# Expert tokens gathered and turned by pairs of experts instead of one expert at a time

## The diff under test

The lists are no longer copied twice. The indices are put once into a zeroed strip; two products with every other column of the identity, accumulated in PSUM, place the even experts' indices at rows 0 to 38 and the odd experts' at rows 39 to 77 of one list of 78 per pair. The plain list, which the scatter at the end still uses, and the gates come from a transpose and two more accumulated products. One gather takes the 78 rows of a pair, one turn of four blocks of 78 columns turns them, one copy takes them out. The gathers wait for the pairs' list alone.

```diff
-    order = [("tokens", e) for e in range(PER_GROUP)]
+    order = [("tokens", 0), ("tokens", 1)]
...
+        pair_idx = sb("pair_idx", [2 * CAP, PAIRS], I32)
...
-        pick = bc_a[0:EXPERTS, 0:208].rearrange("p (k s) -> p k s", s=104)
+        picks = bc_a[0:EXPERTS, 0:288]
+        id_pick, gate_pick = picks[:, 0:3 * CAP], picks[:, 120:120 + 64 + 104]
...
-                for i in range(4):
-                    e = 4 * g + i
-                    b = 2 * (g % 2) + i // 2
+                for p in range(2):
+                    b = 2 * (g % 2) + p
                     pool.indirect_dma_start(
-                        out=TK[b][64 * (i % 2):64 * (i % 2) + CAP, :], out_offset=None, in_=xf_dram,
-                        in_offset=bass.IndirectOffsetOnAxis(ap=idx[:, e:e + 1], axis=0)).then_inc(gathered[b], 16)
+                        out=TK[b][0:2 * CAP, :], out_offset=None, in_=xf_dram,
+                        in_offset=bass.IndirectOffsetOnAxis(ap=pair_idx[:, 2 * g + p:2 * g + p + 1], axis=0)
+                    ).then_inc(gathered[b], 16)
...
-            pool.wait_ge(rows_free, ROW["topk_t"] + 1)
+            pool.wait_ge(pairs_ready, 1)
             for g in range(3):
                 gather(g)
+            pool.wait_ge(rows_free, ROW["topk_t"] + 1)
...
             o = open_row(ROW["topk_t"])
-            for k in range(2):
-                ins = pe.transpose(o[0:104, k * 32:k * 32 + 32], pick[:, k], ident[0:32, 0:32])
+            for j in range(2):
+                pe.matmul(o[0:2 * CAP, 0:PAIRS], id_pick[:, CAP * (1 - j):CAP * (1 - j) + 2 * CAP],
+                          ident[0:EXPERTS, j:EXPERTS:2], start=j == 0, stop=j == 1)
+            pe.transpose(o[0:CAP, 32:64], id_pick[:, CAP:2 * CAP], ident[0:EXPERTS, 0:EXPERTS])
+            for j in range(2):
+                ins = pe.matmul(o[0:104, 64:96], gate_pick[:, 64 * (1 - j):64 * (1 - j) + 104],
+                                ident[0:EXPERTS, 0:EXPERTS], start=j == 0, stop=j == 1)
             ins.then_inc(rows_full, 1)
...
-                for i in range(PER_GROUP):
-                    p, at = i // 2, 64 * (i % 2)
-                    if g == 0 and i:
-                        unread_products(1, COL["up"])
-                    pe.wait_ge(gathered[2 * (g % 2) + p], 32 * (g // 2 + 1))
-                    o = open_row(TOKEN_ROW[4 * g + i])
+                for p in range(2):
+                    if g == 0 and p:
+                        unread_products(2, COL["up"])
+                    pe.wait_ge(gathered[2 * (g % 2) + p], 16 * (g // 2 + 1))
+                    o = open_row(TOKEN_ROW[2 * g + p])
                     for c in range(C):
-                        ins = pe.transpose(o[:, c * CAP:c * CAP + CAP], TK[2 * (g % 2) + p][at:at + CAP, ch(c)],
-                                           ident[at:at + CAP, at:at + CAP])
+                        ins = pe.transpose(o[:, 2 * CAP * c:2 * CAP * (c + 1)], TK[2 * (g % 2) + p][0:2 * CAP, ch(c)],
+                                           ident[0:2 * CAP, 0:2 * CAP])
...
-            for j in range(2):
-                done(dve.tensor_copy(pick[:, 0, 64 * j:64 * j + 40], topi))
-                ins = dve.tensor_copy(pick[:, 1, 64 * j:64 * j + 40], topv)
-                if j == 0:
-                    done(ins)
-            ins.then_inc(pick_ready, 1)
+            done(dve.tensor_copy(id_pick[:, CAP:2 * CAP], topi[:, 0:CAP]))
+            dve.tensor_copy(gate_pick[:, 64:64 + CAP], topv[:, 0:CAP]).then_inc(pick_ready, 1)
             o = filled(ROW["topk_t"])
-            done(dve.tensor_copy(idx[:], o[0:CAP, 0:32]))
-            dve.tensor_copy(gates[0:104, :], o[0:104, 32:64]).then_inc(rows_free, 1)
+            dve.tensor_copy(pair_idx[:], o[0:2 * CAP, 0:PAIRS]).then_inc(pairs_ready, 1)
+            done(dve.tensor_copy(idx[:], o[0:CAP, 32:64]))
+            dve.tensor_copy(gates[0:104, :], o[0:104, 64:96]).then_inc(rows_free, 1)
...
-                for i in range(PER_GROUP):
-                    o = filled(TOKEN_ROW[4 * g + i])
-                    dve.tensor_copy(TKT[g % 2][:, :, i * CAP:i * CAP + CAP],
-                                    o[:, 0:C * CAP].rearrange("p (c s) -> p c s", s=CAP)).then_inc(rows_free, 1)
+                for p in range(2):
+                    o = filled(TOKEN_ROW[2 * g + p])
+                    dve.tensor_copy(TKT[g % 2][:, :, 2 * CAP * p:2 * CAP * (p + 1)],
+                                    o[:, 0:2 * C * CAP].rearrange("p (c s) -> p c s", s=2 * CAP)).then_inc(rows_free, 1)
```

More of the change, by code:

```diff
@@ L89 @@
                 ("slice_kw", 2), ("slice_o", 10), ("gin_t", 10), ("moe_t", 12), ("gate", 1), ("gate_t", 2),
-                ("topk_t", 1), ("expert", EXPERTS + PAIRS)])
+                ("topk_t", 1), ("expert", 2 * PAIRS)])
 COL = first_of([("k", 4), ("q", 4), ("kp", 2), ("qp", 2), ("w1", 4), ("w2", TILES),
@@ L145, in moe_rows @@
 def moe_rows():
-    order = [("tokens", e) for e in range(PER_GROUP)]
+    order = [("tokens", 0), ("tokens", 1)]
     for g in range(EXPERT_GROUPS):
         if g + 1 < EXPERT_GROUPS:
-            order += [("tokens", PER_GROUP * (g + 1) + i) for i in range(PER_GROUP)]
+            order += [("tokens", 2 * g + 2), ("tokens", 2 * g + 3)]
         order += [("out", 2 * g), ("out", 2 * g + 1)]
     at = {x: ROW["expert"] + n for n, x in enumerate(order)}
-    return [at["tokens", e] for e in range(EXPERTS)], [at["out", p] for p in range(PAIRS)]
+    return [at["tokens", p] for p in range(PAIRS)], [at["out", p] for p in range(PAIRS)]
 TOKEN_ROW, PAIR_ROW = moe_rows()
@@ L422, in build @@
         gexp_done, gate_ready = sem("gexp_done"), sem("gate_ready")
-        pick_zero, pick_ready = sem("pick_zero"), sem("pick_ready")
-        act_ones = sem("act_ones")
+        expert_const, pick_ready, pairs_ready = sem("expert_const"), sem("pick_ready"), sem("pairs_ready")
         spilled, xf_stored, base_stored = sem("spilled"), sem("xf_stored"), sem("base_stored")
@@ L788, in _ @@
             pool.wait_ge(rows_full, ROW["gin_t"] + TILES)
-            pool.memset(pick, 0.0).then_inc(pick_zero, 1)
+            pool.memset(picks, 0.0).then_inc(expert_const, 1)
             pool.wait_ge(rows_free, ROW["gate"] + 1)
-            pool.wait_ge(pick_zero, 1)
+            pool.wait_ge(expert_const, 1)
             for b in range(2):
-                pool.memset(ACTT[b][64:96, FT - 1], 1.0).then_inc(act_ones, 1)
-                pool.wait_ge(act_ones, b + 1)
+                pool.memset(ACTT[b][64:96, FT - 1], 1.0).then_inc(expert_const, 1)
+                pool.wait_ge(expert_const, b + 2)
             def gather(g):
                 if g >= 2:
-                    pool.wait_ge(rows_full, TOKEN_ROW[4 * (g - 2) + 3] + 1)
-                for i in range(4):
-                    e = 4 * g + i
-                    b = 2 * (g % 2) + i // 2
+                    pool.wait_ge(rows_full, TOKEN_ROW[2 * (g - 2) + 1] + 1)
+                for p in range(2):
+                    b = 2 * (g % 2) + p
                     pool.indirect_dma_start(
-                        out=TK[b][64 * (i % 2):64 * (i % 2) + CAP, :], out_offset=None, in_=xf_dram,
-                        in_offset=bass.IndirectOffsetOnAxis(ap=idx[:, e:e + 1], axis=0)).then_inc(gathered[b], 16)
+                        out=TK[b][0:2 * CAP, :], out_offset=None, in_=xf_dram,
+                        in_offset=bass.IndirectOffsetOnAxis(ap=pair_idx[:, 2 * g + p:2 * g + p + 1], axis=0)
+                    ).then_inc(gathered[b], 16)
             pool.wait_ge(xf_stored, 32)
             pool.wait_ge(base_stored, 32)
-            pool.wait_ge(rows_free, ROW["topk_t"] + 1)
+            pool.wait_ge(pairs_ready, 1)
             for g in range(3):
                 gather(g)
+            pool.wait_ge(rows_free, ROW["topk_t"] + 1)
             for g in range(EXPERT_GROUPS):
@@ L1051, in _ @@
             act.activation(lg_flat, lg_flat, ACT.Exp).then_inc(gexp_done, 1)
-            act.wait_ge(act_ones, 2)
+            act.wait_ge(expert_const, 3)
             for g in range(EXPERT_GROUPS):
@@ L1659, in _ @@
             for g in range(EXPERT_GROUPS):
-                pe.wait_ge(rows_free, TOKEN_ROW[4 * g + 3] + 1)
+                pe.wait_ge(rows_free, TOKEN_ROW[2 * g + 1] + 1)
                 for c in range(C):
@@ L2234, in _ @@
                     cur, other = other, cur
-            dve.wait_ge(pick_zero, 1)
-            for j in range(2):
-                done(dve.tensor_copy(pick[:, 0, 64 * j:64 * j + 40], topi))
-                ins = dve.tensor_copy(pick[:, 1, 64 * j:64 * j + 40], topv)
-                if j == 0:
-                    done(ins)
-            ins.then_inc(pick_ready, 1)
+            dve.wait_ge(expert_const, 1)
+            done(dve.tensor_copy(id_pick[:, CAP:2 * CAP], topi[:, 0:CAP]))
+            dve.tensor_copy(gate_pick[:, 64:64 + CAP], topv[:, 0:CAP]).then_inc(pick_ready, 1)
             o = filled(ROW["topk_t"])
-            done(dve.tensor_copy(idx[:], o[0:CAP, 0:32]))
```

(12 more changed lines are left out.)

## What the kernel has to compute

```python
k = min(int(bs * C_CAP) // E, bs)              # 1250 // 32 = 39
xf = x.reshape(bs, H)                          # 1250 x 512
Sm = jax.nn.softmax(xf @ W_router + b_router, axis=-1)
G_ek, idx_ek = jax.lax.top_k(Sm.T, k)          # 32 x 39 each
tok_g = xf[idx_ek].reshape(NUM_GROUPS, GROUP_SIZE, k, H)   # 8 groups of 4 experts
up = jnp.einsum('gjkh,ghf->gjkf', tok_g, W_up) + b_up[:, None, None, :]   # f: 1365
act = jax.nn.silu(up).reshape(E, k, D_FF)
Eout = jnp.einsum('ekf,efh->ekh', act, W_down) + b_down[:, None, :]
y = zeros.at[idx_ek.reshape(-1)].add((G_ek[..., None] * Eout).reshape(-1, H))
return x + y
```

## Where the time went without the edit

| | before |
|---|---|
| device time, median of 3 | 1577.39 us (1575.39 to 1579.48) |
| profiled execution, its own time | 1578.8 us |
| span of its trace | 1577.0 us |
| mean granted TensorE clock | 0.964 of full speed |
| TensorE products busy | 1441.9 us (91%) |
| VectorE, ScalarE, GpSimd busy | 671.9, 391.1, 448.4 us |
| moved by DMA | 178.90 MB, mean 113 GB/s |

### Its profile

The page is one execution under the profiler, slowest core; times in us unless marked ns, Lnnn a source line. Parts: engine busy times, 40 slices in busy tenths (PEclk is TensorE's granted clock), DMA queues, the critical chain, the costliest instruction groups (busy, mean ns, idle before and its releaser), DMA issues.

```text
span 1577.0 us, 18764 instructions
## 1 busy us (share of the span) xinstructions
PE 1441.9 (91%) x7181; PEld 963.4 (61%) x7181; DVE 671.9 (43%) x1269; ACT 391.1 (25%) x648; POOL 448.4 (28%) x448
## 2 busy tenths in 40 slices
PE   4999987999999799999999979999999689998986
PEld 2546744544777687666666535788776465554552
DVE  6522037789665424566665240633252741111110
ACT  2310002221412432545444324020162110000100
POOL 2300003002020310788888628020100122322111
PEclk9999998999999799999999999999999799999998
DMA  8000010031200230211110191011003939999995
GB/s 262 29 0 0 1 55 1 1 104 43 84 1 0 87 106 1 60 28 40 26 25 9 39 189 35 1 57 77 1 1 147 375 107 362 382 393 396 410 411 191
DMA packets 44302, 178.90 MB, mean 113 GB/s; under 512 B 6390, under 2 KB 6976, under 8 KB 42293
## 3 DMA queue, kind: packets, MB, share of 16 engines
q1 hardware_dynamic: 40141, 171.87, 30.5%
q0 software_dynamic: 3760, 5.48, 1.6%
q10 hardware_dynamic: 313, 0.35, 0.1%
HBM read 153.46 MB, written 21.66 MB: 111 GB/s over the span
## 4 chain that ended last, share of the span: by engine, by line
PE 77%; DVE 9%; DMA 8%; issue 2%; ACT 2%; POOL 1%; SPq 1%; DVEq 0%; POOLq 0%; ACTq 0%
PE psum L1690 8%; PE psum L1103 8%; PE psum L1094 7%; PE psum L1444 6%; PE psum L1125 4%; DMA arena<-in_w_down 4%; PE psum L1670 4%; PE psum L1430 3%; PE psum L1290 3%; PE psum L1535 3%; DMA arena<-in_w_in 3%; PE psum L1432 2%; PE psum L1244 2%; PE psum L1253 2%; PE psum L1308 2%; PE psum L1597 2%
## 5 line engine op out<-in xcount | busy, mean ns | idle before, releaser
L738 POOL TENSOR_TENSOR arena<-arena 125x420 f32<-125x420 f32 x192 | 178.3, 929 | 27.1
L1690 PE MATMUL psum<-arena 128*39 128x512 f32 (+1 forms) x704 | 157.7, 605 | 10.9 <-DMA arena<-in_w_down 8.5
L2038 DVE TENSOR_REDUCE neg_max<-psum 125x1 fp32r<-125x1250 f32 x80 | 116.8, 1460 | 100.9 <-PE psum L1398 53.3
L1002 ACT ACTIVATE arena<-psum 125x420 f32<-125x420 f32 x240 | 107.5, 522 | 124.9 <-PE psum L1432 124.9
L1690 PEld LDWEIGHTS psum<-arena 128*39 128x39 f32 (+1 forms) x704 | 51.6, 118 | 110.9 <-issue 109.9
L1094 PE MATMUL psum<-arena 128*128 128x512 f32 (+1 forms) x288 | 105.0, 527 | 4.7 <-DMA arena<-in_w_in 4.0
L1444 PE MATMUL psum<-arena 125*64 125x210 f32 x960 | 102.7, 350 | 0.0
L822 POOL DMA_INDIRECT out_x<-arena,idx x32 | 44.9, 1402 | 200.1 <-DMA out_x<-arena,idx 103.3
L1670 PEld LDWEIGHTS psum<-arena 128*128 128x128 f32 (+1 forms) x704 | 94.7, 189 | 7.9 <-issue 7.3
L1670 PE MATMUL psum<-arena 128*128 128x156 f32 (+1 forms) x704 | 96.8, 300 | 1.8 <-DMA arena<-in_w_up 1.4
L2266 DVE TENSOR_SCALAR arena<-psum,gates 39x512 f32<-39x512 f32 x32 | 24.0, 750 | 164.9 <-PE psum L1690 164.6
(11 more groups left out here) (402 smaller groups left out, 2478.7 us busy)
## 6 DMA issues: line engine op xcount, KB each, us to landing
arena<-in_w_down SPq DMA_DIRECT2D x96, 768.0 KB, 19.1
arena<-in_w_up SPq DMA_DIRECT2D x32, 682.5 KB, 19.2
arena<-in_w_down SPq DMA_DIRECT2D x32, 512.0 KB, 19.9
adj<-a_spill SPq DMA_DIRECT2D x1, 5468.8 KB
bc<-k_dram SPq DMA_DIRECT2D x16, 312.5 KB, 4.2
gw<-in_gw SPq DMA_DIRECT2D x2, 2048.0 KB, 9.2
arena<-in_wkqv SPq DMA_DIRECT2D x1, 3072.0 KB, 19.9
a_spill<-adj SPq DMA_DIRECT2D x1, 2843.8 KB
```

What stands on the lines that cost most here:

```text
L738: pool.tensor_tensor(SUMS[rnd % 2], SUMS[rnd % 2], PT[s % P_RING], ALU.add).then_inc(sum_added, 1)
L1002: act.activation(PT[s % P_RING], ring(step_entry(s))[:, 0:QW], ACT.Exp).then_inc(ring_done, 1)
L1690: ins = pe.matmul(o[64 * j:64 * j + CAP, :], ACTT[g % 2][0:w, f, at:at + CAP], DN[e % 5][0:w, f], start=f == 0, stop=f == FT - 1)
L2038: dve.tensor_reduce(neg_max[:, k:k + 1], max_bank[:, 0:N], AX.X, ALU.max, negate=True).then_inc(max_ready, 1)
```

## On the chip

Faster: a run takes 0.5% less time than it did.

The change made the kernel faster: 1569.76 us, the median of ten runs (1567.82 to 1572.39), against 1577.51 us of the kernel before in ten runs beside them. The ratio is 0.995, 95% interval 0.9936 to 0.9964, so some 7.8 us. The forecast was 1572.6 us with a range from 1570.0.

The account below looks back on a forecast made before the run. A serial chain from search to first expert product, then TensorE for four groups and mostly down-weight transfers, were taken to bound the end. Savings 3.3 + 0.8 + 0.7 = 4.8 us gave 1572.6 us, range 1570.0 to 1576.2.

Parts of the forecast that it names:

- the mechanism that was forecast: End of kernel: down-weight transfers start when the first group's products free buffers, so what the front gives is kept.
- The sum: Whole change: 3.3 us front, 0.8 us first group's gap and 0.7 us later groups make 4.8 us.
- The step that failed: First group's up products: first one 3.3 us earlier, near 1283.4 instead of 1286.71; no term for their length or clock.
- The front: From the search's last result to the first up product: fewer copies, gathers and turns bring that product 3.3 us earlier.
- The list: Ahead of the gathers: copies save 0.41 us, five products cost 0.35 more, indices go 0.2 earlier; gathers start 0.25 earlier.
- A gather of 78 rows: GpSimd's gathers: estimated at 1.2 to 1.8 us each, the second starting near 1279 and landing near 1282.2.
- The gap between up and down products: Turns between up and down products: 1.82 us falls to about 1.0 us; the first group's 0.8 us counts.
- Later groups: Groups after the first: savings mostly swallowed by the saturated weight transfers, with perhaps 0.7 us kept.
- The way in which the time was to end on the other side: Gather issue: 78 rows cost say 4 us each, second gather lands 3 us later, about 1580 us; slower had 0.07.

## Afterwards

### Why the time fell further than the prediction said

The main cause: the first group of experts finishes its up products and starts its down products 6.08 us earlier, so the first buffers of down weights are free and reloaded 6.07 us earlier (26.19 instead of 32.26 us after the search ended). From soon after that (13 us) the weight transfers fill the DMA engines at about 396 GB/s in both kernels, and they carry this shift to the end, which comes 8.11 us earlier in the trace; by the device times the gain is about 7.8 us (ratio 0.995, 0.9936 to 0.9964). The 6.08 us are 0.05 us of an earlier list, 2.04 us of fewer gathers, 1.73 us of fewer turns and copies at a higher clock, 1.40 us of faster up products and 0.86 us of a shorter gap behind them. With the change made for the first group alone the reload came 5.29 us and the end 6.48 us earlier. So the mechanism that was forecast held, and it is shown: a front that ends earlier frees the weight buffers earlier, and the end keeps this. The sum was too small, 4.8 us, and its range ended at 1570.0 us, a quarter of a microsecond above the measured 1569.76. To the 8.11 us of the trace some 3.3 us are missing: 1.40 us in the length of the up products, 0.52 us in the front, 0.06 us in the gap and 1.34 us behind the first reload.

- **The step that failed, a term put at nothing without a reason: TensorE's clock.** The prediction let the first up products begin earlier and gave them the same length. Before, the granted clock fell while rows were awaited and turned (TensorE idle 1.27 us ahead of the first turn and in smaller gaps after), to 0.50 just before the up products and 0.56 in their first 3.3 us, and the 88 products took 13.33 us. The next group's 88 took 11.93 us, and both numbers were in the trace of before. After the change two turns instead of four follow closely on the unread products, the clock stays at 1.00, and the products take 11.93 us: 1.40 us that the sum did not have. With them it would have been 6.2 us and 1571.2 us, inside the range. Two runs show that this is the clock: the kernel before with three more unread products (products that only keep TensorE busy), so that TensorE had no idle time ahead of the first turn, kept the clock at 1.00, took 11.93 us with all its gathers unchanged, and ended 3.33 us earlier after the search; the kernel after with seven unread products fewer idled 3.22 us, fell to 0.50, took 13.82 us and ended 3.23 us later. That holds for the traces, one execution of each kernel; by device times the first gained 1.1 us, not clear of noise, and the second lost 2.1 us. How often the clock falls in other executions of the kernel before is not shown. The Trainium skill, page "TensorE: Matmul & The Clock Gate", section "What's actually happening", says that a gate sets the array's clock by how busy the engine has recently been, to half or full rate and nothing between. These traces agree: windows that lie on one side of a step read 0.50 or 1.00.
- **The front was forecast 3.3 us shorter and was 3.82 us shorter.** The list was expected to let the gathers start 0.25 us earlier; they start 0.05 us earlier, since the five small products took 0.58 us more than the two, and not 0.35, which is more than the 0.41 us of the two saved copies; 0.22 us less between the products and the first gather leaves 0.05 us. A gather of 78 rows was put at 1.2 to 1.8 us to issue and took 1.09 and 0.96 us, against 1.05 and 0.91 us for 39 rows: twice the rows cost about 0.05 us more. With two issues instead of four ahead of it, the turn of the second pair begins 2.09 us earlier, of which 0.05 us is the earlier start. The remaining 1.73 us lie behind it: one turn and one copy (1.06 us to the first up product) instead of two turns, unread products at half clock and a copy (2.79 us). In this stretch, too, the clock has a part: keeping it up in the kernel before brought the first up product 1.07 us forward.
- **The gap between up and down products was forecast 0.8 us shorter and was 0.86 us shorter** (1.75 to 0.89 us in the first group). The two turns run one behind the other (0.70 us) without waiting for a copy; what is waited for now is ScalarE's last activation (0.35 us).
- **Later groups were forecast to keep 0.7 us of theirs.** From the first reload to the end the kernel after is 2.04 us shorter, 1.34 us more than forecast. Part is probably theirs: over the traces of six kernels (before, after, two with the change in some groups only, two with another count of unread products) that stretch took 262.0 to 262.4 us with later groups by pairs and 262.8 to 264.0 us by expert, on average 1.2 us apart, where the six later gaps, some 0.86 us each, would add to some 5 us. Most is swallowed by the transfers, as forecast. But kernels that turn the later groups in the same way also differed by up to 1.2 us there, and what sets that was not found, so the size of their share stays open.
- **The way in which the time was to end on the other side**, issues of 4 us for 78 rows, did not come about: they took 0.96 to 1.09 us.

The Trainium skill, page "DMA: Bandwidth & Descriptors", section "Anatomy of one DMA — SWDGE (gpsimd) path", puts a transfer that GpSimd issues at a fixed 2.0 us plus its bytes at 436 GB/s, and the fixed part mostly into completion. An estimate from it is 2.2 us for 39 rows and 2.4 us for 78, 0.2 us apart. The traces agree that twice the rows cost far less than a second gather, with other numbers: the median from issue to landing, 1270 to 1345 us, is 2.7 us for 39 rows and 3.2 us for 78, 0.5 us apart, and over the whole run, most of it beside the weight transfers, 5.3 and 6.3 us.

### What to carry to other kernels

When a serial stretch ahead of a large block of products gets shorter, price the block as well: look at its granted clock and compare its length with that of the same block later in the trace, for the idle time that goes may take a low clock with it (here 13.33 us against 11.93 us). Where transfers saturate later on, ask when the first buffer is freed: here shifts of 1.5 to 6.1 us reached the end whole, while of some 5 us saved in the later gaps little did. And when the program ahead of the change scatters by more than the effect, as here (up to 6 us between traces, where single parts of the change were worth 3), compare traces from a common event and not by their spans.

### What the runs showed of the hardware that was not expected

In the kernel before the clock fell to half although TensorE had not been idle for longer than 1.27 us at a time since 1275.8 us: the stretch from 1276.0 to 1282.0 us still read 1.00 with TensorE busy for 4.73 of 6.00 us, and the next two read 0.69 and 0.50. With the first group turned by expert but the lists by pairs, nearly the same idle time (1.32 us) was followed by a fall only after the turns, so the moment of the fall is not fixed by that gap alone. An indirect gather of twice the rows cost GpSimd about 0.05 us more to issue (0.96 against 0.91 us). And three more products that nobody reads (1.3 us of TensorE's time) brought the old kernel's first reload 2.48 us and its end 3.33 us forward in the trace, though its device time gained only 1.1 us (ratio 0.9974 to 1.0005), which noise could give.
